# Products of the identity with itself at the waits of TensorE, in a rotation and three transformer layers

## The diff under test

A helper `fill` issues products of the 128x128 identity with itself (f32, 128 columns) into a bank or a half bank that holds nothing in use. Nobody reads the results. They go in at these places; each layer has 26, and the rotation's end has 12, 90 in all.

```diff
                 if l == 0:
                     pe.wait_ge(s["z_x"], LT * B)
                     transposes(units_a[l], 0)
+                    for _ in range(12):
+                        pe.matmul(ps[:, 4, 0:P], ident[:], ident[:], start=True, stop=True)
...
+                def fill(bank, n, column=0):
+
+                    for _ in range(n):
+                        pe.matmul(ps[:, bank, column:column + P], ident[:], ident[:], start=True, stop=True)
...
                     scores(b, 4)
+                    if b == 0:
+                        pe.wait_ge(s["t_ve"], (l * B + 1) * LT)
+                        fill(MISC, 2)
...
                     values(b, 0)
+                    if b == 0:
+                        fill(MISC, 3)
                     pair_scores(b, 2)
                     scores(b, 5)
+                    if b == 0:
+                        fill(MISC, 2)
...
                     scores(b, 6)
+                    if last or b == 0:
+                        fill(OUT, 3, T)
...
                     if b:
                         project(before, 0)
+                    else:
+                        fill(MISC, 4)
                     maxima(b, 1)
...
                         scores(b + 1, 0)
                         if inside or l == 0:
                             next_h(b)
+                        if not inside:
+                            fill(EXACT, 3)
...
                     if more:
                         scores(b + 1, 1)
+                        if not inside:
+                            fill(EXACT, 6)
```

## The program it belongs to

```python
x_rot = x + jnp.einsum('btd,nd->btn', z_rot - z, U)          # rotation; z_rot = z @ expm(A)
# each layer, with shifts, scales and gates (mods) from the condition
h = _modulate(_layernorm(x), shift_msa, scale_msa)
q, k, v = split_heads(h @ W_qkv + b_qkv)
attn = jax.nn.softmax(jnp.einsum('blhd,bmhd->bhlm', q * scale, k), axis=-1)
o = jnp.einsum('bhlm,bmhd->blhd', attn, v).reshape(b, l, c)
x = x + gate_msa * (o @ W_proj + b_proj)
h = _modulate(_layernorm(x), shift_mlp, scale_mlp)
x = x + gate_mlp * (jax.nn.gelu(h @ W_fc1 + b_fc1) @ W_fc2 + b_fc2)   # third layer: top 2 of 4 experts
```

## Baseline

| | us |
|---|---|
| median of 3 runs (lowest to highest) | 1868.08 (1857.01 to 1872.04) |
| the profiled execution: time, span | 1859.84, 1858.1 |
| TensorE (PE) busy | 1703.9, 92% of the span |
| VectorE (DVE) busy | 1186.5, 64% |
| ScalarE (ACT) busy | 794.0, 43% |
| chain that ended last | PE 76%, DVE 15%, ACT 5% |

### Profiler output for the unedited kernel

One profiled execution on the slowest core, in us unless ns is written; L12 is line 12 of the kernel. 1 busy time (PEld: TensorE's weight loads), 2 busy tenths in 40 slices (PEclk: granted clock), 3 DMA queues, 4 the chain that ended last, 5 costly groups with the idle time before them and its releaser, 6 DMA issues.

```text
span 1858.1 us, 32750 instructions
## 1 busy us (share of the span) xinstructions
PE 1703.9 (92%) x13313; PEld 1404.8 (76%) x13313; DVE 1186.5 (64%) x3411; ACT 794.0 (43%) x1360; POOL 20.3 (1%) x37
## 2 busy tenths in 40 slices
PE   8768976999989998999989988999899999999998
PEld 4456855777768986777769876777678999999997
DVE  6788946677765656777756656777754644745434
ACT  2000014555544543555545444555553444544432
POOL 1300000000000000000000000000000000000000
PEclk9999998999989997999989988999999999999999
DMA  5122000000001100010010000100021211132100
GB/s 149 36 62 61 2 1 1 7 24 19 10 4 39 41 17 1 14 33 8 8 39 22 20 17 1 30 17 11 5 56 57 68 55 49 42 97 61 48 3 26
DMA packets 36119, 58.46 MB, mean 31 GB/s; under 512 B 4517, under 2 KB 30448, under 8 KB 35970
## 3 DMA queue, kind: packets, MB, share of 16 engines
q1 hardware_dynamic: 35970, 56.38, 10.8%
HBM read 53.78 MB, written 2.53 MB: 30 GB/s over the span
## 4 chain that ended last, share of the span: by engine, by line
PE 76%; DVE 15%; ACT 5%; issue 2%; DMA 1%; POOL 0%; DVEq 0%; SPq 0%; POOLq 0%; ACTq 0%
PE ps L1556 29%; PE ps L1742 18%; PE ps L1686 6%; PE ps L1614 4%; PE ps L1699 4%; ACT p_t L657 4%; DVE nmax L1126 4%; PE ps L1376 2%; PE ps L1659 2%; PE ps L1385 2%; PE ps L1670 1%; PE ps L1574 1%; PE ps L1370 1%; DVE k_lo L1120 1%; PE ps L1420 1%
## 5 line engine op out<-in xcount | busy, mean ns | idle before, releaser
L1233 DVE TENSOR_TENSOR mid_l<-mid,mid_h 128x512 fp32r<-128x512 f32 x216 | 148.9, 692 | 254.0 <-ACT mid L748 251.9
L1126 DVE TENSOR_REDUCE nmax<-ps 128x4 f32<-128x1024 f32 x192 | 234.9, 1224 | 86.2 <-PE ps L1659 85.1
L747 ACT ACTIVATE mid_h<-ps 128x512 fp32r<-128x512 f32 x216 | 129.7, 600 | 347.8 <-PE ps L1556 347.1
L657 ACT ACTIVATE p_t<-ps 128x1024 f32<-128x1024 f32 x192 | 196.9, 1026 | 165.5 <-PE ps L1686 165.5
L1742 PE MATMUL ps<-w_h,mid_h 128*128 128x288 f32 x864 | 256.7, 297 | 7.5 <-DVE mid_l L1233 5.0
L1742 PE MATMUL ps<-w_h,mid_l 128*128 128x288 f32 x864 | 255.7, 296 | 0.0
L1742 PE MATMUL ps<-w_l,mid_h 128*128 128x288 f32 x864 | 255.7, 296 | 0.0
L1742 PEld LDWEIGHTS ps<-w_h,mid_h 128*128 128x128 f32 x864 | 163.8, 190 | 18.2 <-DVE mid_l L1233 9.2
L1742 PEld LDWEIGHTS ps<-w_l,mid_h 128*128 128x128 f32 x864 | 163.6, 189 | 8.9
L1742 PEld LDWEIGHTS ps<-w_h,mid_l 128*128 128x128 f32 x864 | 163.1, 189 | 0.0
L1686 PE MATMUL ps<-q_r,k_r 32*128 32x256 f32 x768 | 129.6, 333 | 21.1 <-ACT p_t L657 17.8
(11 more groups left out here) (285 smaller groups left out, 3399.9 us busy)
## 6 DMA issues: line engine op xcount, KB each, us to landing
stage<-in_L_cond_w_dram SPq DMA_DIRECT2D x36, 576.0 KB
stage<-in_L_cond_w_dram SPq DMA_DIRECT2D x36, 144.0 KB
gate_a<-mods_scratch SPq DMA_DIRECT2D x24, 144.0 KB, 3.6
gate<-mods_scratch SPq DMA_DIRECT2D x24, 144.0 KB, 4.0
x_sb<-in_x_dram SPq DMA_DIRECT2D x1, 2304.0 KB, 23.5
stage<-in_L_cond_W_fc_dram SPq DMA_DIRECT2D x4, 576.0 KB
out_dram<-x_sb SPq DMA_DIRECT2D x4, 576.0 KB, 3.8
w_nat<-in_L_cond_W_dram SPq DMA_DIRECT2D x4, 567.0 KB
```

What stands on the lines that cost most here:

```text
L657: act.activation(p_t[:, n % PSLOTS, :, :, :], ps[:, EXACT:EXACT + 2, :].rearrange("p i (m t) -> p i m t", m=LT), ACT.Exp, scale=SCALE).the ...
L747: act.activation(mid_h[:, m % RING, :], ps[:, hidden_bank(n, m), :], ACT.Gelu_apprx_tanh)
L1126: V.tensor_reduce(nmax[:, :, 2 * p:2 * p + 2, ONE].rearrange("p l i -> p i l"), ps[:, MAXIMA:MAXIMA + 2, :].rearrange("p i (l t) -> p i l ...
L1233: V.tensor_tensor(mid_l[:, m % RING, :], mid32[:, m % RING, :], mid_h[:, m % RING, :], ALU.subtract).then_inc(s["m_lo"], 1)
```

## Forecast, written ahead of the run

The prediction took TensorE to bound the kernel, slowed by clock falls after short idle waits. Of about 37 us it took 25 us as saved, less 3 us added: 22 us, 1868 to 1846 us, range 1828 to 1862.

## On the chip

Change in run time: -1.3%.

The kernel with the products takes 1843.09 us (median of 4 runs, 1842.61 to 1844.35), the kernel before 1870.06 us in the same comparison (4 runs, 1857.01 to 1873.95): a ratio of 0.9872, 95% interval 0.9833 to 0.9911. The profiled execution after took 1842.61 us, with a span of 1840.9 us and a granted clock of 0.991, where the one of before had 1858.1 us and 0.971. The spread of the runs shrank as well, from 17 us to 2 us.

The account below looks back on a forecast made before the run.

Parts of the forecast that it names:

- Price: Cost of the added products: 0.25 us per 128-column product, 0.48 us at the low clock; about 3 us added on the path.
- the twelve at the rotation's end: Twelve products in the 4.31 us idle at the rotation's end take 3 to 5.8 us; the clock rises among them.
- The other side: Clock falls anyway, products at 0.48 us overrun their gaps: about 10 us more, 1878 us; slower by over 1%: chance 0.04.
- Worth: Clock deficits of six stretches sum to 49 us, about 37 us without idle time and waits; 25 us taken as saved.
- The last turns of layers 0 and 1: From the values to the first hidden tile all runs slow; full clock there gives 4 to 6 us each.
- The second dip of layer 1's first batch: Later low-clock stretch of a first batch: gaps nearly filled, about 4 us gained in layers 1 and 2.
- The first dip: Low-clock stretch among a first batch's first scores: gain doubtful, as half of the stretch stays idle.

## Looking back

### Why the prediction was nearly right in the sum and not in its terms

The prediction said 1846 us (1828 to 1862), faster by over 1% with a chance of 0.57; measured were 1843.09 us and a ratio of 0.9872.

**The main cause** is the one it named: the products keep TensorE at 2.4 GHz through its short waits for ScalarE and VectorE (at the rotation's end they bring it back sooner), and most of the work behind these waits no longer runs at 1.2 GHz. The mean granted clock rose from 0.971 to 0.991 between the two profiled executions. What shows it is a kernel with the same 90 products at the same places, streaming 4 columns each in place of 128: the products held TensorE about as long (1.50 us for 1.60 us, six of them), the clock was 0.956 to 0.969, and the time 1880.53 us, 37.4 us above that with 128 columns. So it is not enough here that the engine is occupied: in one stretch of that kernel it was busy for 14.75 of 15 us, with a granted clock of 0.66.

**Price.** It estimated 0.25 us for a product at the full clock; measured are 0.255 us start to start (302.95 - 301.42 us for six). It put about 3 us on the path. The lead (how much earlier the same instruction starts in the kernel after) shrank by 0.87, 0.86 and 0.86 us behind the three layers' first values, and by 0.36 us at three products among layer 0's first scores: 2.95 us in all. As it said, the clock rose among the twelve at the rotation's end.

**The other side.** It priced a kernel whose clock falls all the same at 10 us more than before, 1878 us. The kernel with 4 columns is that case by its time: 12.2 us more than the kernel before, 1880.53 us. Whether by that sum is not shown, as its clock was also lower than that of the kernel before.

**Worth: the step that failed in size.** It took 25 us of about 37 us of dips (stretches at the low clock) as saved, by local terms from one execution. Term by term, as the lead grew in the two profiled executions:

- The last turns of layers 0 and 1 were to give 4 to 6 us each; they gave 3.3 us each. A dip remains in both: in layer 0 the stretch at 540 us stands at 0.89, in layer 1 those at 930 and 945 us at 0.92 and 0.97. The waits for the output's transposition (1.01 us) and for q (1.26 us) hold no products. With the products of the last turns alone put in, both turns ran at 1.00 in the profiled execution and gave 4.8 us each, as forecast.
- The second dip of layer 1's first batch was to give about 4 us and gave 2.5 us (lead 5.17 to 7.67 us). Layer 2 gave 5.5 us over the same stretch, because in the kernel before the second dip lasted longer there and a short third one followed (the stretches at 1125 and 1140 us stood at 0.73 and 0.96).
- The first dip, called doubtful, vanished in layers 1 and 2, but was worth only 1.7 and 1.8 us. At the full clock VectorE's maxima set the pace there. The timeline of the kernel before in layer 1:

```profile
700.46 0.79 PE L1659 MATMUL ps<-k_r,q_r 32*128 32x256 f32 x4 [1.81 <-DVE nmax L1126]
...
703.16 0.79 PE L1659 MATMUL ps<-k_r,q_r 32*128 32x256 f32 x4
```

and the same scores in the kernel after:

```profile
696.13 0.50 PE L1666 MATMUL ps<-k_r,q_r 32*128 32x256 f32 x4 [0.57 <-DVE nmax L1126]
...
698.73 0.50 PE L1666 MATMUL ps<-k_r,q_r 32*128 32x256 f32 x4 [0.99 <-DVE nmax L1126]
```

From one to the next it is 2.70 us at the low clock and 2.60 us at the high one: the faster TensorE waits 0.99 us for the reduction instead.

- The rotation's end and layer 0's first batch gave 1.4 us on the whole. Of a lead of 2.6 us some 1.5 us went again in batch 1, which has no products and ran at the full clock before; in the kernel after it falls to 1.2 GHz:

```profile
335.57 0.68 PE L1556 MATMUL ps<-wv_h,h_l 128*128 128x288 f32 x2
...
336.90 1.77 PE L1706 MATMUL ps<-p_t,v_sb 128*32 128x256 f32 x16
```

The last turn of layer 2 gave nothing. With small losses between them these terms make 17.2 us, not the 22 us forecast. That the medians still came out 25 to 27 us apart is due to what the prediction left out: the profiled execution of before took 1859.84 us, 8 to 10 us less than the medians of its kernel. In 35 further executions of that kernel the time ran from 1855.58 us at a clock of 0.973 to 1877.56 us at 0.961, with more dips at the lower clock. The products take these away too. So the sum was near in part by luck: two errors offset each other.

Whether a given wait lets the clock fall depends on the moment at which it comes: behind the same wait of 1.1 us in layer 0's last turn the values took 1.54 us in the kernel before, and 1.07 us, at the full clock, in a kernel with the products of the last turns alone left out. With the products of the last turns alone taken out the kernel took 1844.76 us, 1.7 us more than with all; with these alone put in, 1858.59 us, 9.8 us less than before. So the products of the first batches and the rotation's end bring most of it, and by the medians the parts do not add up. The split is not settled closer than that: a dip that is left falls in one place in one kernel's profiled execution and in another place in the next.

The Trainium skill bears on these waits. Its page "TensorE: Matmul & The Clock Gate", section "Part 1: The HAM clock gate", says that the low clock is the default and activity releases it. It also says that the number of slow products at a kernel's start differs from run to run, with the moment at which the kernel starts. The clock of one unchanged program differs from run to run here too (0.960 to 0.974), but by falls in its middle; whether the cause is the same, no run here shows. The section "HAM oscillation — how this bites in real kernels" tells of one long idle gap between bursts, the section "A second HAM failure mode: psum-queue depth-cycling" of short idle times that come often enough. The last turn of layer 0 in the kernel before is of the second kind: the idle gaps in the 8 us ahead of its fall were three, of 0.92, 0.53 and 1.12 us. The first two of them, of the kernel before:

```profile
536.95 0.41 PE L1574 MATMUL ps<-ident,xn 128*128 128x128 f32 x2 [0.92 <-DVE k_lo L1120]
...
541.24 0.39 PE L1686 MATMUL ps<-q_r,k_r 32*128 32x256 f32 x2 [0.53 <-ACT p_t L657]
```

### What to carry to other kernels

Read the granted clock beside the busy share: where TensorE waits several times for about a microsecond within a few, the dense work after the waits may run at half speed, and products into a free bank, with as many columns as here (128) and sized to the gap, can buy it back. Price what runs behind the gap, not the dip: where another engine sets the pace, a restored clock turns into waiting. Look for products of few columns as well: TensorE counts as busy on them. And profile more than one execution before sizing such a gain, for a program near the edge differs from itself by 1%.

### What the runs showed of the hardware that was not expected

- TensorE occupied by weight loads and 4-column products (14.75 of 15 us busy) did not keep its clock (0.66); the same products with 128 columns, each in about the same time, did (1.00 in layer 1's first batch).
- An f32 product of 4 columns on a 128x128 weight costs nearly what one of 128 columns costs: 0.24 us against 0.255 us, start to start (304.24 - 302.81 us and 302.95 - 301.42 us for six).
- One unchanged program differs by 22 us (1855.58 to 1877.56 us) through the clock alone to all appearance, as the granted clock follows in every group (0.973 to 0.961).
- The clock also falls without any idle time, and there too behind products of 4 columns. In the third layer's MLP the logits of the 4 experts take 28 records of 4 columns, about 3.2 us with TensorE busy throughout. In the kernel after the clock falls at their end and the hidden layer behind them starts slowly (1.20 us for its first two records, against 0.73 us at the full clock at 558.93 us):

```profile
1407.26 0.28 PE L1556 MATMUL ps<-wg_h,h_h 128*128 128x4 f32 x2
...
1410.21 0.35 PE L1556 MATMUL ps<-wg_t,h_tl 96*128 96x4 f32 x1
1410.42 1.20 PE L1556 MATMUL ps<-h_h,w_h 128*128 128x512 f32 x2
```

```profile
1410.00:1425.00 15.00, 15.00 (x81) 13.44 (x82) 8.10 (x30) 4.94 (x10) 0.00 (x0) 0.89 0.01 1
```

  In the seven profiled executions, of the kernel before, the kernel after and the others, every fall in an MLP behind attention's last turn, but for the one when TensorE has finished at the kernel's end, comes during such logits or within 1.0 us behind them. The MLPs of layers 0 and 1, which have no logits, show none. The second dip of layer 2's last turn begins at logits as well, in the kernel before and in the kernel after. Not all logits are followed by a fall (those at 1617 us of the kernel after are not), and no run here changed them.
